# The output stores of a last stage, issued from GpSimd instead of SyncE

**Profiler page.** One profiled execution on the slowest core, in us unless ns is written; L12 is line 12 of the kernel. 1 busy time (PEld: TensorE's weight loads), 2 busy tenths in 40 slices (PEclk: granted clock), 3 DMA queues, 4 the chain that ended last, 5 costly groups with the idle time before them and its releaser, 6 DMA issues. The chain is left out here.

```text
span 2662.9 us, 54970 instructions
## 1 busy us (share of the span) xinstructions
PE 2546.8 (96%) x14752; PEld 2185.7 (82%) x14753; DVE 2330.7 (88%) x4857; ACT 1869.5 (70%) x3643; POOL 1913.9 (72%) x1653
## 2 busy tenths in 40 slices
PE   6888769999999999999999999999999899999999
PEld 5666658888888888888888888888887688888888
DVE  5666479999999999999999999999998588888888
ACT  2444458888888888888888888989888333333332
POOL 4888759999999999999999999999999200000000
PEclk8999989999999999999999999999999899999999
DMA  7994234443443433434334343343442599999996
GB/s 260 343 353 149 75 127 151 151 156 140 153 153 146 158 142 150 156 143 158 144 147 158 142 158 147 144 158 142 158 150 101 214 376 379 374 382 377 378 378 260
DMA packets 152382, 541.15 MB, mean 203 GB/s; under 512 B 18607, under 2 KB 20091, under 8 KB 152334
## 3 DMA queue, kind: packets, MB, share of 16 engines
q1 hardware_dynamic: 141468, 515.50, 51.1%
q0 software_dynamic: 9408, 24.25, 3.0%
q10 hardware_dynamic: 1458, 0.84, 0.1%
HBM read 272.41 MB, written 269.57 MB: 204 GB/s over the span
## 5 line engine op out<-in xcount | busy, mean ns | idle before, releaser
L1279 PE MATMUL banks<-MLH,wTH 128*128 128x512 f32 x1568 | 545.2, 392 | 3.2 <-DVE MLH L1331 3.2
L885 POOL TENSOR_TENSOR wL<-w,wH 128x1024 fp32r<-128x1024 f32 x196 | 471.6, 2406 | 2.8 <-ACT wH L1023 2.7
L1280 PE MATMUL banks<-MLH,wTL 128*128 128x256 f32 x1568 | 438.9, 280 | 0.0
L1358 ACT ACTIVATE wTH<-wTg 128x2048 fp32r<-128x2048 f32 x98 | 188.1, 1919 | 351.2 <-PE banks L1280 351.1
L900 POOL TENSOR_TENSOR w<-e,erec 128x1024 f32<-128x1024 f32 x196 | 374.6, 1911 | 0.3 <-DVE erec L980 0.3
L1279 PEld LDWEIGHTS banks<-MLH,wTH 128*128 128x128 f32 x1568 | 294.9, 188 | 69.0 <-ACT MLH L1376 3.5
L1073 PE MATMUL banks<-CL,yTH 128*128 128x512 f32 x784 | 325.7, 415 | 4.1 <-DVE yTL L985 4.0
L1091 PE MATMUL banks<-wL,yH 128*128 128x512 f32 (+1 forms) x784 | 326.0, 416 | 2.6 <-POOL wL L885 2.6
L1093 PE MATMUL banks<-wH,yL 128*128 128x512 f32 (+1 forms) x784 | 311.7, 398 | 0.0
L1074 PE MATMUL banks<-CH,yTL 128*128 128x512 f32 x784 | 309.5, 395 | 0.0
L1075 PE MATMUL banks<-CH,yTH 128*128 128x512 f32 x784 | 309.3, 394 | 0.0
(11 more groups left out here) (212 smaller groups left out, 6917.1 us busy)
## 6 DMA issues: line engine op xcount, KB each, us to landing
wT_s<-wT SPq DMA_DIRECT2D x196, 512.0 KB, 3.3
wTg<-wT_s SPq DMA_DIRECT2D x98, 1024.0 KB, 7.2
nbr<-fill SPq DMA_DIRECT2D x98, 512.0 KB
ns<-nbr SPq DMA_DIRECT2D x98, 512.0 KB, 4.9
x_s<-x SPq DMA_DIRECT2D x98, 512.0 KB, 2.7
x1g<-x_s SPq DMA_DIRECT2D x98, 512.0 KB, 9.0
xs<-in_x SPq DMA_DIRECT2D x97, 512.0 KB, 4.0
out_x<-res SPq DMA_DIRECT2D x97, 512.0 KB, 5.8
```

The source lines that it names most:

```text
L885: pool.tensor_tensor(wL[:, r2, :], w[:, r2, :], wH[:, r2, :].bitcast(F32), ALU.subtract).then_inc(wL_ready, 1)
L1279: pe.matmul(to[:, :], wTH[:, r, at], MLH[:, k, :], start=(k == 0), stop=False)
L1280: last = pe.matmul(to[:, D:2 * D], wTL[:, r, at], MLH[:, k, D:2 * D], start=False, stop=(k == HC - 1))
```

**Starting point.**

| | before |
|---|---|
| median of 3 runs | 2665.75 us (2665.37 to 2666.44) |
| the profiled execution's own time | 2664.78 us |
| its span in the trace | 2662.9 us |
| busy over the span: TensorE, VectorE, ScalarE, GpSimd | 96%, 88%, 70%, 72% |
| first and last store of the last stage issued | 2121.5 us, 2659.5 us |
| DMA packets of hardware queue q1, software queue q0 | 141468, 9408 |

**Reference program.**

```python
x = x + gnn(_layernorm(x), edges)          # neighbour means, relu(h @ W + b), row norm
h = _layernorm(x)                          # 8 heads of 64, 64 slices
slice_weights = softmax((x_mid @ W_slice + b_slice) / temp)            # per node, head: 64 weights
slice_token   = einsum('bhnc,bhng->bhgc', fx_mid, slice_weights) / (slice_norm + 1e-5)
out_slice     = softmax(q @ k.T * SCALE) @ v                           # among the 64 slices
out_x         = einsum('bhgc,bhng->bhnc', out_slice, slice_weights)    # back to the nodes
x = x + out_x @ W_out + b_out
```

**Change tried.** The stores of the last stage move from SyncE's program to GpSimd's. They wait for the same semaphore, write the same rows and raise the same semaphores. SyncE keeps the loads and the wait for all stores at the end.

```diff
                 pool.memset(attT[0:HD, :, 1, :], 0.0).then_inc(cleared, 1)
                 pool.memset(attT[HD:P, :, 0, :], 0.0).then_inc(cleared, 1)
 
+                def step(turn, j):
+                    g = turn * SLOTS2 + j
+                    if inside(g, GROUPS):
+                        pool.wait_ge(added, 2 * g + 2)
+                        if isinstance(g, int) and g == GROUPS - 1:
+                            pool.dma_start(out_last, res[0:LAST_ROWS, j % 2, :]).then_inc(out_sent[j % 2], 16)
+                        else:
+                            pool.dma_start(row(out_g, g), res[:, j % 2, :]).then_inc(out_sent[j % 2], 16)
+
+                run_steps(pool, GROUPS, 0, SLOTS2, 1, step)
...
                         sp.dma_start(x1g[:, j, :], row(x1_g, g)).then_inc(w_in[j], 16)
-                    g = turn * SLOTS2 + j - SLOTS2 + 1
-                    if inside(g, GROUPS):
-                        r = (j - SLOTS2 + 1) % 2
-                        sp.wait_ge(added, 2 * g + 2)
-                        if isinstance(g, int) and g == GROUPS - 1:
-                            sp.dma_start(out_last, res[0:LAST_ROWS, r, :]).then_inc(out_sent[r], 16)
-                        else:
-                            sp.dma_start(row(out_g, g), res[:, r, :]).then_inc(out_sent[r], 16)
-
-                run_steps(sp, GROUPS, SLOTS2 - 1, SLOTS2, 1, step)
+
+                run_steps(sp, GROUPS, 0, SLOTS2, 1, step)
                 for i in range(2):
                     sp.wait_ge(out_sent[i], 16 * (GROUPS // 2))
```

**Outcome.** Change in run time: +1.3%.

| | before | changed |
|---|---|---|
| median | 2666.01 us (4 runs, 2665.37 to 2666.44) | 2698.71 us (4 runs, 2696.62 to 2708.32) |
| ratio, 95% interval | | 1.013 (1.0106 to 1.0154) |
| span of the profiled execution | 2662.9 us | 2697.7 us |
| first and last store of the last stage issued | 2121.5 us, 2659.5 us | 2119.1 us, 2688.9 us |
| from the last store's issue to the end of the span | 3.4 us | 8.8 us |

The change costs 32.7 us.

What follows compares the result with a forecast made beforehand. TensorE was taken to set the last stage's pace, 5.53 us a group, and to see nothing of the change; the last store alone adds time: 2665.75 + 1.3 = 2667 us, range 2664 to 2677.

Steps and rivals of the forecast that it cites:

- The step that failed: Last stage, a store's time to land: today's 5.8 us plus 1.3 for GpSimd's issuing gives 7.1 us, within the 8.1 allowed.
- The added 1.3 us: GpSimd's way of issuing a store, estimated from its gathers' 4.0 us to landing against 2.7 for a plain store.
- The limit: Last stage, two result buffers: a store may take 2 x 5.53 - 2.97 = 8.1 us to land before VectorE waits.
- The rival that was named: Last stage: stores land behind their loads at 10.4 us, VectorE waits, some 112 us lost, 2778 us; slower had chance 0.21.
- The end: After the last stage's steady stretch: only the very last store, which nothing hides, costs 1.3 us more.

**Why the prediction was wrong.**

The forecast was no change beyond 0.2%, at 2667 us with 2677 as the upper bound; the measured 2698.71 us is 32.7 us over the kernel before.

**The main cause.** In the changed kernel SyncE issues the first load of a step, 1 MB, 0.46 us ahead of GpSimd's store, because GpSimd takes 0.64 us from the finished add to the issue and SyncE 0.18. A store that leaves behind this load lands in 8.0 us (median) instead of 5.8, and with two result buffers VectorE has to wait for it. When GpSimd's store was made to leave ahead of the loads, with all else as in the change, it landed in 5.1 us and the kernel took 2672.9 us. When the late stores were left late and a third buffer was added, it took 2672.5 us. So the late landing makes the loss only through the two buffers, and the order makes the landing late. That the loads left later in the first cure isn't what helped: with the loads of the changed kernel held back by some 4 us or more, so that they left 1.5 to 1.8 us ahead of the next store, the stores landed in 7.8 us and the kernel took 2715.3 us. Together that is some 26 of the 32.7 us, as either cure, the order or the third buffer, brings 2698.7 us down to under 2673. All six arrangements of issuer and order say the same:

| store issued by | ahead of the loads, or with them | behind the first load |
|---|---|---|
| SyncE, the loads' own queue | 5.8 us to landing, 2666.0 us | 9.7 us, 2791.8 us (mostly 1.2 to 1.4 us behind) |
| ScalarE, another hardware queue | 5.5 us, 2666.5 us | 7.7 us, 2731.4 us (1.1 us behind) |
| GpSimd, the software queue | 5.1 us, 2672.9 us | 8.0 us, 2698.7 us (0.46 us behind) |

**The step that failed** is the store's landing time. The prediction took the old 5.8 us, added 1.3 us for GpSimd's way of issuing, and found that 7.1 us fits. The 5.8 us belonged to a store that left ahead of its loads, and the step kept it for one that doesn't; the measured term is 8.0 us. The added 1.3 us was taken from gathers, another kind of transfer, and had the wrong content: with nothing beside it GpSimd's store landed in 3.0 us, as SyncE's first store of the stage did in the kernel before.

**The limit was right in kind, and too wide by half a microsecond.** The prediction allowed a store 8.1 us to land before VectorE has to wait. That counted SyncE's 0.17 us from the add to the store's issue; with GpSimd's 0.64 it is 7.6. The median of 8.0 lies just over it and the longest landing is 9.6, so VectorE waited in 53 of 98 groups, 86.8 us, and two groups took 11.64 us by the chain of waits instead of 11.06.

**The rival that was named** was near this mechanism: the store lands behind its loads. Its price of 112 us was too high, as it let the store wait for both loads of the step (10.4 us). On two queues the store shares the engines once it starts, and its 8.0 us are less than the 9.5 us of the second load; only on one queue, with the loads put ahead, did it come near that: 9.7 us to landing and 125 us in all. A slower kernel had 21 chances in 100 where the trace gave a reason for more: the old program issued the store first and the 1 MB load 0.64 us behind it, and the change gave that up.

**The end** was sized at 1.3 us for the last store. From its issue to the end of the span it is 8.8 us instead of 3.4, so 5.4 us. The two runs with GpSimd's stores and no waits for buffers (a third buffer; the store made to leave first), 2672.5 and 2672.9 us, stand some 5 to 7 us over the kernel before, about that much.

**What was right:** ScalarE never waited for a load, and the DMA engines can move all the bytes on two queues at TensorE's pace, 379 GB/s with three buffers against 376 to 381 before.

The Trainium skill says in "DMA: Bandwidth & Descriptors", section "Issuing engines are not separate DMA queues", that transfers issued by several engines run on the same 16 DMA engines and interleave there. The runs agree: with the stores on GpSimd's queue and three buffers the total was 379 GB/s, against 376 to 381 before. The same page of the Trainium skill, under "Queues, rings and completion order", says that each DMA engine takes turns between the queues that have work. The packet rows agree once a store has started: in one microsecond with three buffers it has 56 packets and the loads 58. By turns alone, though, a store whose packets were waiting there wouldn't stand still until over 3 us after its issue; the late start rests on the measurement alone.

**What stays open** is where a store that is issued 0.1 to 1.1 us behind a load spends its first 3 us, when it has a queue of its own. The packet rows show the late start and not the stage that holds it. What fills the last 5.5 us of a program whose last transfer GpSimd issued isn't shown either.

**What to carry to other kernels.**

When a transfer moves to another engine's queue, what changes first may be its order against the transfers that the old program issued behind it: look at the two issue times in the timeline, since 0.7 us in the order decided 2.9 us of landing here (8.0 us against 5.1). A buffer ring's slack is counted from the add to the landing with the new engine's reaction in it, and against the spread of the landings, not their median. If a store must move, let it be issued first, or give it one buffer more.

**What the runs showed of the hardware.**

- Issue order counts across queues. GpSimd's store landed in 5.1 us when issued 0.22 us ahead of SyncE's 1 MB load, and in 8.0 us when issued 0.46 us behind it; ScalarE's in 5.5 us when issued in the same moment as the load, and in 7.7 us when 1.1 us behind.
- GpSimd's queue cost a plain 512 KB store little by itself: 3.0 us to landing with nothing beside it, against 3.0 us for SyncE's first store of the last stage and 2.7 us (median) for SyncE's stores of that size in the stage before.
- In the loop GpSimd's store left 0.64 us after the add that it waited for, and SyncE's 0.17 us. Two register instructions of GpSimd's loop are part of the 0.64: its last store, outside the loop, left 0.29 us after its add.
- A program that ended with a store from GpSimd ran on for 8.8 to 8.9 us after that store's issue; from SyncE or ScalarE it was 3.4 to 3.5 us.
